# Attention of six of eight batches placed in steps between feed-forward units, the value product transposed, the weight scale folded into the cast

### Which function is being tuned?

```python
# x: 8 batches x 256 rows x 128, ctx: 8 x 64 x 64, 16 heads of 8
x = x + attention(layernorm(x), ctx)      # softmax(q k^T / sqrt(8)) v, then Wo
h = layernorm(x)
x = x + sum over 8 experts of (silu(h @ Wg[e]) * (h @ Wu[e])) @ Wd[e]   # 128 -> 512 -> 128
```

### What was edited?

After the change only batches 0 and 1 go through attention ahead of the feed-forward loop. Batches 2 to 7 go through it in 22 steps each beside the units: the two batches of chunk c + 1 beside chunk c, the first from unit 0, the second from unit 10. The eight steps that carry an Exp for a pair of batches lie in units 8 to 11 and 18 to 21. The value product has the values as stationary 128x32 operand and the probabilities as 256 moving columns, four row groups into four 32-row parts of one PSUM bank; row sums come from matmuls with ones, so the transposition of the output falls away. The f16 weights are written by an activation with the scale, and their low parts by one operation that scales and subtracts; the separate scaling on VectorE goes, and low parts move from GpSimd to VectorE. All loops are unrolled in the program. The core of the diff:

```diff
+        OFF = (0, 10)
+        def pieces(c, k):
+            return [(CB * c + CB + n, k - OFF[n]) for n in range(CB) if c + 1 < NC and 0 <= k - OFF[n] <= 21]
...
-            for u in range(U - 4, U):
-                prob_low(u, u % 2, True)
-            with pool.Fori(1, E_MID + 2) as e:
-                weights_low(e)
 @block.gpsimd: def _(pool)
+            def attention(b, s):
+                if 8 <= s < 12:
+                    prob_low(b, s - 8, s - 7)
+                if 12 <= s < 14 and b + 2 < B:
+                    key_operand(b + 2, s - 12)
...
+            def exps(b, r0, r1, bank):
+                act.wait_ge(s_st_ps, R * b + r1)
+                if b > 0:
+                    act.wait_ge(s_pl, n_max(b - 1, r1 - 1))
+                nc.scalar.activation(prob[:, r0:r1, :], ps[:, bank:bank + r1 - r0, :], ACT.Exp).then_inc(s_p, 1)
...
-                act.wait_ge(s_wsc, e * 3 + (m + 1))
-                nc.scalar.copy(w16[:, m, bass.ds(e, 1), :], w32[:, m, bass.ds(e, 1), :]).then_inc(s_wh, 1)
+                nc.scalar.activation(w16[:, m, e, :], w32[:, m, e, :], ACT.Copy, scale=wscale[:, m:m + 1]).then_inc(s_wh, 1)
...
 @block.scalar: def _(act)
+            def attention(b, s):
+                if 6 <= s < 8:
+                    shift_rows(b, 2 * (s - 6), SC_BANK)
+                    shift_rows(b, 2 * (s - 6) + 1, SC_BANK)
+                if 8 <= s < 12:
+                    exps(b, s - 8, s - 7, SH_BANK)
+                    high_part(b, s - 8, s - 7)
+                if s == 20:
+                    rows_high(b)
+            for c in range(NC):
+                for k in range(UN):
+                    i, e, u = c * UN + k, k // FT, k % FT
                     silu(i, u)
+                    for b, s in pieces(c, k):
+                        attention(b, s)
...
+                    if i > 0:
+                        high(i - 1)
+                    if c == 0 and u < 3 and e + 1 < E:
                         weight_high(u, e + 1)
...
-                nc.vector.tensor_scalar(w32[:, m, bass.ds(e, 1), :], w32[:, m, bass.ds(e, 1), :], wscale[:, m:m + 1], None, ALU.mult).then_inc(s_wsc, 1)
+                nc.vector.scalar_tensor_tensor(out=w16[:, 3 + m, e, :], in0=w32[:, m, e, :], scalar=wscale[:, m:m + 1], in1=w16[:, m, e, :],
+                                               op0=ALU.mult, op1=ALU.subtract).then_inc(s_wl, 1)
...
 @block.tensor: def _(pe)
+            def values(b):
+                pe.wait_ge(s_ph, n_max(b, R - 1))
+                pe.wait_ge(s_pl, n_max(b, R - 1))
+                terms = [(part, n, a) for a in range(2) for part in (p_hi, p_lo) for n in range(3)]
+                for k, (part, n, a) in enumerate(terms):
+                    for r in range(R):
+                        nc.tensor.matmul(ps[32 * r:32 * r + 32, O_BANK[b], 0:LQ], v_part[n][:, b, 2 * r + a, :], part[:, r, LQ * a:LQ * a + LQ],
+                                         start=(k == 0), stop=(k == len(terms) - 1))
+                terms = [(part, a) for a in range(2) for part in (p_hi, p_lo)]
+                for k, (part, a) in enumerate(terms):
+                    for r in range(R):
+                        mm = nc.tensor.matmul(ps[32 * r:32 * r + 32, O_BANK[b], LQ:2 * LQ], v_ones[:, a, :], part[:, r, LQ * a:LQ * a + LQ],
+                                              start=(k == 0), stop=(k == len(terms) - 1))
+                mm.then_inc(s_o_ps, 1)
...
+            def attention(b, s, c):
...
+                if s < 4:
+                    if s > 0:
+                        pe.wait_ge(s_nm, n_max(b, s - 1))
+                    scores(b, s, SC_BANK)
+                if s == 5:
+                    maxima_T(b, SC_BANK)
...
+                if 8 <= s < 12:
+                    pe.wait_ge(s_p, n_max(b, s - 8) - 1)
+                    shifted(b, s - 8, SH_BANK)
+                if s == 14:
+                    pe.wait_ge(s_xl, b)
+                    values(b)
+                if s == 16:
+                    project(b)
+                if s == 20:
+                    rows2_T(b)
+            for c in range(NC):
+                pe.wait_ge(s_xl, CB * c + CB)
+                for k in range(UN):
+                    i, e, u = c * UN + k, k // FT, k % FT
+                    gate_up(i, c, e, u)
+                    for b, s in pieces(c, k):
+                        attention(b, s, c)
...
+                    if i >= 2:
+                        down(i - 2)
```

More of the change, by code:

```diff
@@ L51, in build @@
     FT = F // P
-    WE = FT * P
+    UN = E * FT
     KT_TILES = B * LK // P
-    assert D == P and 2 * LK == P and FT == 4 and CH == 512 and NT == 16
+    assert D == P and 2 * LK == P and FT == 4 and CH == 512 and NT == 16 and CB == 2 and UN == 32
     with ExitStack() as es:
@@ L107, in build @@
         k_op = [sb(f"k_op{i}", [P, R, J * LK], F32R) for i in range(2)]
[L108 to L114, removed]
+        nmax = sb("nmax", [P, T, R, J])
@@ L142, in build @@
[L142 to L145, removed]
+        sg = [sb(f"sg{u}", [P, CH]) for u in range(4)]
+        h32 = sb("h32", [P, 4, CH])
+        hh = [sb(f"hh{u}", [P, CH], F16) for u in range(4)]
+        hl = [sb(f"hl{u}", [P, CH], F16) for u in range(4)]
+        yT = sb("yT", [P, CH])
+        y_sb = [sb(f"y_sb{i}", [P, CH]) for i in range(2)]
@@ L159, in build @@
+        s_qop = [sem(f"q_operand_loaded{i}") for i in range(2)]
         s_s_ps, s_nm, s_nmh, s_nml = sem("scores_in_psum"), sem("max_ready"), sem("max_hi"), sem("max_parts")
@@ L201, in _ @@
+            sp.dma_start(ctx_sb, c_view).then_inc(s_ctx, 16)
+            for b in range(CB):
+                sp.dma_start(x_by_b[:, b:b + 1], x_view[:, b:b + 1]).then_inc(s_x[b], 16)
+            sp.dma_start(wk_sb[0:DC, :], Wk).then_inc(s_wk, 16)
+            sp.dma_start(wk_sb[DC:DC + 1, :], bk.rearrange("(a d) -> a d", a=1)).then_inc(s_wk, 16)
             sp.dma_start(wq_sb[:, :], Wq).then_inc(s_wq, 16)
-            rows(1)
+            for a in range(3):
+                sp.dma_start(bq_op[32 * a:32 * a + 32, :], bq.rearrange("(r d) -> d r", r=R), allow_slow_non_contiguous=True).then_inc(s_bq, 16)
@@ L203, in _ @@
+            sp.dma_start(bq_sb[:, :], bq.rearrange("(d a) -> d a", a=1)).then_inc(s_bq, 16)
             sp.dma_start(wv_sb[0:DC, :], Wv).then_inc(s_wv, 16)
             sp.dma_start(wv_sb[DC:DC + 1, :], bv.rearrange("(a d) -> a d", a=1)).then_inc(s_wv, 16)
+            rows(1)
+            sp.dma_start(bo_sb[:, :], bo.partition_broadcast(P)).then_inc(s_bo, 16)
+            sp.dma_start(wo_sb[:, :], Wo).then_inc(s_wo, 16)
+            for e in range(0, E, 2):
+                weights(e)
             rows(2)
@@ L222, in query_operand @@
[L222 to L247, removed]
+            def query_operand(b):
+                i, n = b % 2, b % CB
+                sp.wait_ge(s_st_ps, R * (b - 2) + R)
+                for r in range(R):
+                    rows = slice(32 * r, 32 * r + 32)
+                    for to, src in ((0, q_hi), (32, q_lo), (64, q_hi)):
+                        sp.dma_start(q_op[i][to:to + 32, r, :].bitcast(F32), src[rows, n, :].bitcast(F32)).then_inc(s_qop[i], 16)
@@ L248, in _, with store @@
+            def store(c):
                 sp.wait_ge(s_y, c + 1)
                 sp.dma_start(out_view[:, CB * c:CB * c + CB],
-                             y_sb[c % 2].rearrange("p (b t d) -> p b t d", b=CB, t=T)).then_inc(s_out[c % 2], 16)
+                             y_sb[c % 2][:, :].rearrange("p (b t d) -> p b t d", b=CB, t=T)).then_inc(s_out[c % 2], 16)
+            for c in range(1, NC):
+                sp.wait_ge(s_qch, c)
+                sp.wait_ge(s_qcl, c)
+                for b in range(CB * c, CB * c + CB):
+                    query_operand(b)
+                if c >= 2:
+                    store(c - 2)
@@ L251, in _ @@
+            for c in range(NC - 2, NC):
+                store(c)
             for i in range(2):
@@ L344, in _, with norm_rows @@
-            with pool.Fori(1, E_MID + 2) as e:
-                weights_low(e)
-            root2(1)
-            rows2(1)
-            with pool.Fori(E_MID + 2, E) as e:
-                weights_low(e)
-            for c in range(2, NC):
-                root2(c)
-                rows2(c)
+            def norm_rows(c, t):
+                if t == 0:
+                    pool.wait_ge(s_rstd, c + 2)
+                    pool.wait_ge(s_xnT_ps, c + 1)
+                n = 4 * c + t
+                pool.tensor_scalar(xn[:, t, :], x_sb[:, n, :], mv[:, n, 0:1], rstd[:, n:n + 1], ALU.subtract, ALU.mult).then_inc(s_xn, 1)
@@ new lines, in _ @@
+            pool.wait_ge(s_krow, 1)
+            root(0, 2, 1)
+            root(2, 4, 2)
+            for n in range(3):
+                pool.memset(v_part[n][:, :, :, :].rearrange("p b r c -> p (b r c)").bitcast(F32), 0.0).then_inc(s_vz, 1)
+            pool.memset(nmax_parts[:, :, :, :], 0.0).then_inc(s_np, 1)
```

(364 more changed lines are left out.)

799 lines of the change are left out of this document (241 added, 558 removed).

### Where does the old version spend its time?

How to read it: one execution, slowest core, us unless ns; L and a number is a source line. 1 busy time by engine, 2 the same in 40 slices (tenths; PEclk the granted TensorE clock), 3 DMA queues, 4 the chain that set the end, 5 groups by cost and what they waited for, 6 DMA issues and landing times.

```text
span 380.0 us, 7654 instructions
## 1 busy us (share of the span) xinstructions
PE 346.1 (91%) x2280; PEld 183.7 (48%) x2280; DVE 300.4 (79%) x509; ACT 230.4 (61%) x375; POOL 104.3 (27%) x88
## 2 busy tenths in 40 slices
PE   7975969995889888999999999999999999999994
PEld 6354759785754333333444344444434444444441
DVE  7998899899898999897667867776676667666664
ACT  3465656585386776775656566566656656666662
POOL 5266475876242443871000220000040000000000
PEclk9698587898579999999999999999999999999999
DMA  5993442110000000000000000000000000000000
GB/s 152 338 331 72 108 106 46 43 42 3 3 2 0 0 0 0 0 2 0 1 30 0 0 0 0 0 13 17 0 0 0 2 0 29 0 0 0 0 0 28
DMA packets 13640, 12.97 MB, mean 34 GB/s; under 512 B 1842, under 2 KB 10804, under 8 KB 13620
## 3 DMA queue, kind: packets, MB, share of 16 engines
q1 hardware_dynamic: 13620, 12.72, 12.1%
HBM read 7.73 MB, written 1.05 MB: 23 GB/s over the span
## 4 chain that ended last, share of the span: by engine, by line
PE 64%; DVE 25%; issue 5%; ACT 4%; POOL 1%; DVEq 0%; POOLq 0%; ACTq 0%
PE ps L1009 18%; PE ps L1011 17%; PE ps L1010 17%; DVE p_lo L775 4%; DVE prob L770 3%; DVE nmax L610 3%; DVE nmax_parts L615 2%; PE ps L908 2%; DVE nmax_parts L617 2%; DVE w L635 2%; DVE wmaxe L666 2%; PE ps L855 1%; PE ps L864 1%; PE ps L893 1%; PE ps L884 1%
## 5 line engine op out<-in xcount | busy, mean ns | idle before, releaser
L1009 PE MATMUL ps<-xh,w 128*128 128x512 f16 x256 | 97.6, 381 | 0.5 <-DVE xl L661 0.3
L1011 PE MATMUL ps<-xh,w 128*128 128x512 f16 x256 | 97.5, 381 | 0.0
L1010 PE MATMUL ps<-xl,w 128*128 128x512 f16 x256 | 97.5, 381 | 0.0
L775 DVE TENSOR_TENSOR p_lo<-prob,p_hi 128x512 f16<-128x512 f32 x128 | 88.2, 689 | 0.1
L487 ACT CAST p_hi<-prob 128x512 f16<-128x512 f32 x128 | 77.8, 608 | 0.4 <-DVE prob L770 0.4
L770 DVE SCALAR_TENSOR_TENSOR prob<-ps,fac,sg 128x512 f32<-128x512 f32 x64 | 48.0, 749 | 32.7 <-ACT sg L483 32.6
L770 DVE SCALAR_TENSOR_TENSOR prob<-ps,fac,xnT 128x512 f32<-128x512 f32 x64 | 47.9, 749 | 30.3 <-ACT xnT L483 30.0
L483 ACT ACTIVATE xnT<-ps,fac 128x512 f32<-128x512 f32 x64 | 44.0, 687 | 46.0 <-PE ps L1011 45.8
L483 ACT ACTIVATE sg<-ps,fac 128x512 f32<-128x512 f32 x64 | 43.9, 686 | 39.3 <-PE ps L1011 39.2
L1009 PE MATMUL ps<-p_hi,w 128*128 128x512 f16 x128 | 48.7, 380 | 7.4 <-DVE p_lo L775 7.2
L1011 PE MATMUL ps<-p_hi,w 128*128 128x512 f16 x128 | 48.5, 379 | 0.0
(11 more groups left out here) (118 smaller groups left out, 435.4 us busy)
## 6 DMA issues: line engine op xcount, KB each, us to landing
w<-in_L_ffn_Wg SPq DMA_DIRECT2D x4, 512.0 KB, 8.6
w<-in_L_ffn_Wu SPq DMA_DIRECT2D x4, 512.0 KB, 7.7
w<-in_L_ffn_Wd SPq DMA_DIRECT2D x4, 512.0 KB, 9.6
q_op<-w SPq DMA_DIRECT2D x12, 128.0 KB, 2.4
x_sb<-in_x SPq DMA_DIRECT2D x4, 256.0 KB, 3.4
w<-q_hi SPq DMA_DIRECT2D x12, 64.0 KB, 2.1
w<-q_lo SPq DMA_DIRECT2D x12, 64.0 KB, 2.0
q_op<-w SPq DMA_DIRECT2D x12, 64.0 KB, 2.1
```

What stands on the lines that cost most here:

```text
L775: nc.vector.tensor_tensor(hl[u], h32[u], hh[u], ALU.subtract).then_inc(s_hl, 1)
L1009: nc.tensor.matmul(dst, ws_hi, hi, start=start, stop=False)
L1010: nc.tensor.matmul(dst, ws_hi, lo, start=False, stop=False)
L1011: return nc.tensor.matmul(dst, ws_lo, hi, start=False, stop=stop)
```

### How fast was the old version?

| | before |
|---|---|
| median time | 382.12 us |
| the profiled execution's span | 380.0 us |
| TensorE busy | 346.1 us (91%) |
| VectorE busy | 300.4 us (79%) |
| ScalarE busy | 230.4 us (61%) |
| GpSimd busy | 104.3 us (27%) |
| DMA, mean | 34 GB/s |

### Faster or slower?

Slower: a run takes 16.8% more time than it did.

The changed kernel takes 445.74 us (median of five runs, 444.75 to 451.17) against 382.16 us before; the ratio is 1.1684, with a 95% interval of 1.1623 to 1.1745. It is slower by some 64 us. The profiled execution has a span of 449.4 us, against 380.0 us before; it is the longest of the five (451.17 us, 5.4 us over the median, at a mean granted clock of TensorE of 0.893 against 0.907 to 0.915 in the others), so sums taken from its trace come out some us above the medians.

The account below looks back on a forecast made before the run. ScalarE's table loads between Exp and Silu were taken to pace 24 loop units. Terms: head 75, 128 plain units 248, six batches 45, those 24 units 73, first-chunk weights 10, tail and launch 7; sum 458 us, range 425 to 490.

Parts of the forecast that it names:

- The mechanism: ScalarE in the loop: one Exp between two Silus in each of 24 units forces 48 table loads of 1.283 us.
- the start of the loop: Head of the kernel: the loop starts after two batches, at 75 us instead of 107, so 32 us are lost.
- the cost of the 24 units with an Exp: Loop: ScalarE needs 5.0 us per unit against a pitch of 1.94; 24 x 3.0 = 73 us are added.
- the other work in the loop: Loop, beside plain units and loads: 45 us for six batches on TensorE and 10 us left in the first chunk.
- the value product: TensorE in the loop: 64 matmuls of 256 columns per batch, 6.8 us if they run one behind the other.
- the smaller products: TensorE in the loop: with them a batch takes 7.5 us instead of 6.8, 45 us in all.
- 10 us for weights in the first chunk: First chunk: the folded weight scale relieves VectorE there only; 10 us are left of the former 16 over 62.
- The way to a faster kernel that was named: Loop: one table serves both functions and column groups overlap; 73 and some 25 us go, ending at 360; faster 0.05.
- a loss of clock: TensorE in the loop: clock losses while it waits would push the time above 458 us; no size given.

### Why was the prediction right?

The forecast was 458 us, within 425 to 490, and the kernel took 445.74 us against 382.16. The mechanism was the right one. The sum came out 2.8% high, and that it came so near is partly luck, since its errors cancel. Against the trace of the profiled execution (449.4 us) the start of the loop was forecast 6.2 us too late, the cost of the 24 units with an Exp 7.0 us too low, and the other work in the loop 9.8 us too high, this last with two much larger errors of opposite sign inside it.

**The main cause**: Exp of the attention now runs between the Silus of the feed-forward loop, and ScalarE loads a table at each change of function. The trace of the changed kernel has 48 loads of 1.283 us in the loop, 61.6 us. With the loads taken away alone (Silu in Exp's place, the same instruction otherwise) the kernel took 387.7 us, so they cost 58 of the 64 us. Taking away half of them gave 416.6 us (one run), the midpoint. Putting 24 tiny Exps between the Silus of the kernel before, with nothing else of the change, brought that one from 382.05 to 435.2 us. And with Tanh in place of Silu, which needed no load next to Exp, the changed kernel took 387.4 us (one run).

The Trainium skill, "ScalarE: Activation LUTs", section "Table sets: the hidden batching unit", says that functions are loaded in sets and that all calls of one set should be done before the next. These traces agree: 48 loads where Exp and Silu alternate, none where Exp and Tanh do. Its section "What ACT_TABLE_LOAD costs" adds a drain of 1.38 us to each load of 1.283 us. No such drain shows here: a unit of 5.09 us has no gap of more than 0.03 us on ScalarE, the next activation starts 0.01 us after a load ends, and 24 loads fewer saved 29 us, 1.2 us each.

**The 24 units.** The forecast listed ScalarE's work in a unit with an Exp step as 5.0 us against 1.94, since TensorE can run only two units ahead, and took 73 us for 24 units. Measured was 5.08 us, and 5.71 us in most units of the first chunk, where a weight cast of 0.72 us joins the list; together the 24 units lie 80.0 us over the plain pitch of 1.94 us (126.6 against 46.6). This step held. Not all of the 80.0 us is the loads' price: without them the same units still lie 23.0 us over the pitch (69.6 us together), because TensorE has attention work in them, so the loads account for 57.0. ScalarE's idle time in other units did not help, since the load has to lie between the two functions: in the kernel before ScalarE is idle for 24 of the 62 us of a chunk, and the 24 tiny Exps added to it cost 53 us all the same.

**The start of the loop.** Forecast 75 us, measured 68.8 us for the first Silu, 39.8 us earlier than before. The direction and most of the size held.

**The six batches on TensorE, mis-sized twice.** The forecast priced the value product at 6.8 us for a batch, 64 matmuls of 256 columns one behind the other, and the smaller products at 0.7 us: 45 us for six batches, plus 10 us for weights in the first chunk, 55 us. In the changed kernel the four 32-column groups overlap. Matmuls of TensorE in order of time there:

```profile
157.76 0.51 PE L808 MATMUL ps<-p_hi,v_part 128*32 128x256 f16 x12
...
158.10 0.50 PE L808 MATMUL ps<-p_lo,v_part 128*32 128x256 f16 x12
...
158.42 0.50 PE L808 MATMUL ps<-p_hi,v_part 128*32 128x256 f16 x12
...
158.75 0.50 PE L808 MATMUL ps<-p_lo,v_part 128*32 128x256 f16 x12
...
159.08 0.28 PE L813 MATMUL ps<-p_hi,v_ones 128*32 128x256 f16 x4
```

Twelve matmuls start every 0.33 us, so all 64 take 1.86 us, to the next down product at 159.62: five us a batch, 30 us in all, were too much. The smaller products were priced far too low. In the kernel without the loads, from its first Silu to that of chunk 3 (the stretch's TensorE busy time and granted clock, then the groups of the scores, L786, and the shifted scores, L799):

```profile
68.70:316.30 247.60, 227.20 (x1408) 113.43 (x1406) 200.60 (x324) 169.87 (x296) 74.39 (x62) 1.00 0.03 10
...
L799 PE MATMUL ps<-q_op,k_op 128*128 128x256 f32 x48 | 13.7, 367 | 0.0
L786 PE MATMUL ps<-k_op,q_op 96*128 96x256 f32 x48 | 12.3, 339 | 5.2 <-DVE nmax L558 5.1
```

TensorE is busy there for 227.2 us, 41.0 us more than 96 plain units (186.2). The value products are 11.2 of them (6 x 1.86), so by subtraction some 30 us are other products, most of them for the six batches (the kernel before has 8.7 us over its plain units in the same chunks, 194.9 busy), where the forecast had 4. That 45 us came near 41 is luck. In the changed kernel a part of this work lies in the 24 units with an Exp, under ScalarE's list, and outside them the excess was 45.2 us (311.4 - 186.2 - 80.0), of which TensorE waited some 7; the rest is its own matmuls, at a lower clock in some units (below).

The 10 us for the weights were too much as well: the former excess of 16 us was read from a stretch of 78 us that is longer than the first chunk, whose Silus take 73.9 us (12 over 62). Without the loads the first chunk took 86.5 us and the second, which has no weight casts, 81.4: some 5 us.

**The way to a faster kernel that was named** was that nothing is reloaded and the column groups overlap, at 360 us. The overlap came true. The loads taken away give 387.7 us and not 360, for they cost 58 us and not 73, and the smaller products use up what the overlap saves. Even then the move of attention beside the loop is no gain, because the 39.8 us off the head return as 45.4 us more in the three chunks (247.6 against 202.2 us).

**The clock.** The forecast left a loss of clock open, without a price. The mean granted clock in the first three chunks is 0.91 with the loads and 1.00 without. In the units with loads ScalarE is full, so the slower matmuls there cost nothing; elsewhere the chunks lose 6.8 us more than those units explain (63.8 of 311.4 against 247.6, less 57.0). Of these, 6.5 us lie in the two units directly behind each group of Exp steps in chunks 1 and 2. Three stretches of the changed kernel (start and end, length, TensorE busy; the granted clock is third from the end): a group of four Exp steps, the units behind it, and a later stretch:

```profile
234.70:255.30 20.60, 11.81 (x49) 5.05 (x47) 9.07 (x11) 20.22 (x26) 7.83 (x8) 0.90 0.11 29
255.30:261.70 6.40, 6.36 (x16) 2.31 (x17) 2.95 (x4) 2.42 (x5) 1.88 (x2) 0.53 0.05 14
...
362.00:372.00 10.00, 10.00 (x105) 5.53 (x104) 8.18 (x17) 4.75 (x8) 0.70 (x1) 1.00 0.01 2
```

TensorE is busy for only 11.8 of 20.6 us beside the Exp steps. Behind them it is busy throughout, but at a granted clock of 0.53, near the lower of its two levels (1.2 GHz against 2.4), and the loop's matmuls start 0.43 us apart instead of 0.215. The second of these two units takes 3.60 us there and 1.94 us in the kernel without loads. The medians with and without the loads differ by 58 us, only 1 us more than the 57.0 of the 24 units, so other executions probably lose less in this way than the profiled one.

### What carries over to other kernels?

Before work of one stage is placed beside another, list the functions that ScalarE will alternate between: two loads of 1.283 us for each step cost more here (58 us) than the shorter stage ahead of the loop gave (40 us). That an engine is idle on average does not hide a load that must lie between two of its instructions in one unit; add up that engine's list for one unit and compare it with the pitch. And work moved beside a loop whose TensorE is already full is not hidden: here, even without the loads, more came back in the loop (45.4 us) than was saved ahead of it (39.8 us).

### What did the runs show of the hardware?

Four matmuls into the four 32-partition parts of one bank, 256 columns each, start 0.11 us apart as a group (twelve in 0.33 us), about what one of 256 columns takes by the loop's spacing (half of 0.215 us). The Trainium skill, "TensorEngine Tiling (Array Packing)", section "Theoretical Speedup", gives up to four times for a dimension of 32; the trace agrees, with 64 matmuls in 1.86 us against 6.9 us one behind the other (64 x 0.1075, an estimate), 3.7 times.

A difference of two SBUF tiles on VectorE takes 0.68 us in the median, but 1.23 us when it starts while GpSimd runs one of its own. Instructions of the changed kernel in order of time:

```profile
198.16 1.16 POOL L271 TENSOR_TENSOR p_lo<-prob,p_hi 128x512 f16<-128x512 f32 x1 [4.22 <-ACT p_hi L399]
...
198.63 1.23 DVE L703 TENSOR_TENSOR hl<-h,hh 128x512 f16<-128x512 f32 x1 [2.26 <-ACT hh L457]
```

In the changed kernel's loop all 24 differences on VectorE (L703) that started during a GpSimd difference of probabilities (L271) took 1.22 to 1.24 us, and the 87 with no GpSimd instruction beside them 0.69 us at most. So the low parts of the probabilities on GpSimd would delay the low part of h, the very thing that TensorE waits for when no table is loaded (13.0 us). That the two are cause and effect is argued from these rows: no run took the GpSimd instruction away.
